# An attention and mixture-of-experts layer on eight cores: expert blocks divided at an expert boundary, empty lanes left out of gather and scatter, two weight chunks issued ahead of the gather

### What does this kernel compute?

```python
def reference(x, Wq, bq, Wk, bk, Wv, bv, Wo, bo, Wg, W1, W2, W3, bias):  # x: 4 x 2048 x 2048
    x = _layernorm(x + attention(x, Wq, bq, Wk, bk, Wv, bv, Wo, bo))  # 16 heads of 128, rotary
    # the second half, where the change acts: 8 experts, two of them for each token
    router_logits = x @ Wg.T
    routing_weights = sigmoid(router_logits)
    _, top_k_index = top_k(routing_weights + bias, 2)
    top_k_weights = take_along_axis(routing_weights, top_k_index, axis=1)
    top_k_weights = top_k_weights / top_k_weights.sum(axis=-1, keepdims=True)
    expert_w = einsum('tk,tke->te', top_k_weights, one_hot(top_k_index, 8))
    h1 = einsum('th,efh->tef', x, W1)          # W1, W3: 8 x 1024 x 2048, W2: 8 x 2048 x 1024
    h3 = einsum('th,efh->tef', x, W3)
    g = silu(h1) * h3 * expert_w[:, :, None]
    return _layernorm(x + einsum('tef,ehf->th', g, W2))
```

### What was edited?

The number of front blocks is no longer about half of all. It is the largest expert boundary that is at most 12 blocks from the front (fc_), or the number of blocks less 11 where that is more (fn_). A block from fn_ on goes to the slots of the back. Slots with no block then lie among the others of one parity, and load no weights. Lanes with no token had row 0 gathered and their result added to 128 spare rows of y_rows; now gather and scatter use one index list (sidx), where an empty lane is out of bounds and is skipped. The spare rows and their fill go. In the loop over slots from 2 on, weight chunks 0 and 1 of slot n+2 are issued before the gather of slot n+2, once the W1 product of slot n is done; before, they came right behind that gather, which waits for pe_xgT of slot n+1.

```diff
-DS_OH, DS_ONP, DS_END = 15, 47, 66
+DS_OH, DS_ONP, DS_END = 15, 50, 67
 NSEQ = 23
...
-    s_y = nc.dram_tensor("y_rows", [TL + 128, D], F32, kind="Internal").ap()
+    s_y = nc.dram_tensor("y_rows", [TL, D], F32, kind="Internal").ap()
...
-    gidx = nc.alloc_sbuf_tensor("gidx", [128, NSEQ], U32)
     sidx = nc.alloc_sbuf_tensor("sidx", [128, NSEQ], U32)
...
+    vl_ = at("vl_", 55 * K + 256, NSEQ, F32)
+    cf_ = at("cf_", 55 * K + 512, 8, F32)
+    fc_ = at("fc_", 55 * K + 544, 1, F32)
+    fn_ = at("fn_", 55 * K + 576, 1, F32)
...
-        v.tensor_scalar(u2_.ap(), A(en_, 7, 1), 2.0, None, ALU.mult).then_inc(sem.dve_step, 1)
+        v.scalar_tensor_tensor(cf_.ap(), en_.ap(), 12.5, en_.ap(), ALU.is_le,
+                               ALU.mult).then_inc(sem.dve_step, 1)
         v.wait_ge(sem.dve_step, 33)
         v.tensor_scalar(fr_.ap(), sq_.ap(), -1.0, 0.0, ALU.add,
                         ALU.max).then_inc(sem.dve_step, 1)
+        v.tensor_scalar(u2_.ap(), A(en_, 7, 1), 2.0, None, ALU.mult).then_inc(sem.dve_step, 1)
         v.wait_ge(sem.dve_step, 34)
+        v.tensor_reduce(fc_.ap(), cf_.ap(), AX.X, ALU.max).then_inc(sem.dve_step, 1)
+        v.wait_ge(sem.dve_step, 35)
+        v.tensor_tensor(fr_.ap(), fr_.ap(), sq_.ap(), ALU.add).then_inc(sem.dve_step, 1)
+        v.wait_ge(sem.dve_step, 36)
         v.tensor_scalar(od_.ap(), sq_.ap(), -2.0, u2_.ap(), ALU.mult,
                         ALU.add).then_inc(sem.dve_step, 1)
-        v.wait_ge(sem.dve_step, 35)
-        v.tensor_tensor(fr_.ap(), fr_.ap(), sq_.ap(), ALU.add).then_inc(sem.dve_step, 1)
         v.wait_ge(sem.dve_step, 37)
-        v.tensor_tensor(fr_.ap(), fr_.ap(), od_.ap(), ALU.min).then_inc(sem.dve_step, 1)
-        v.tensor_scalar(u2_.ap(), A(en_, 7, 1), 99.0, 15.0 - 16 * 99.0, ALU.mult,
-                        ALU.add).then_inc(sem.dve_step, 1)
+        v.scalar_tensor_tensor(fn_.ap(), A(en_, 7, 1), -11.0, fc_.ap(), ALU.add,
+                               ALU.max).then_inc(sem.dve_step, 1)
         v.wait_ge(sem.dve_step, 39)
-        v.scalar_tensor_tensor(sq_.ap(), fr_.ap(), u2_.ap(), fr_.ap(), ALU.is_ge,
-                               ALU.add).then_inc(sem.dve_step, 1)
+        v.tensor_tensor(od_.ap(), od_.ap(), fr_.ap(), ALU.subtract).then_inc(sem.dve_step, 1)
+        v.wait_ge(sem.dve_step, 41)
+        v.scalar_tensor_tensor(od_.ap(), sq_.ap(), fn_.ap(), od_.ap(), ALU.is_ge,
+                               ALU.mult).then_inc(sem.dve_step, 1)
+        v.wait_ge(sem.dve_step, 42)
+        v.tensor_tensor(sq_.ap(), fr_.ap(), od_.ap(), ALU.add).then_inc(sem.dve_step, 1)
         kte = tm2.ap().rearrange("p (k t) -> p k t", k=2)
...
-        v.tensor_scalar(u2_.ap(), A(en_, 7, 1), 17.0, None, ALU.max).then_inc(sem.dve_step, 1)
-        v.wait_ge(sem.dve_step, 50)
+        v.scalar_tensor_tensor(vl_.ap(), sn_.ap(), fn_.ap(), A(dcst, C_PAR, NSEQ), ALU.is_ge,
+                               ALU.is_equal).then_inc(sem.dve_step, 1)
+        v.wait_ge(sem.dve_step, 53)
...
-        v.wait_ge(sem.dve_step, 51)
-        v.tensor_scalar(sn_.ap(), A(dcst, C_SEQ, NSEQ), u2_.ap(), None,
-                        ALU.is_lt).then_inc(sem.dve_step, 1)
-        v.wait_ge(sem.dve_step, 56)
-        v.tensor_tensor(ne_.ap(), ne_.ap(), sn_.ap(), ALU.mult).then_inc(sem.dve_step, 1)
         v.wait_ge(sem.dve_step, 57)
+        v.tensor_tensor(ne_.ap(), ne_.ap(), vl_.ap(), ALU.mult).then_inc(sem.dve_step, 1)
...
-        v.wait_ge(sem.dve_step, 63)
-        v.tensor_copy(gidx.ap(), tok.ap()).then_inc(sem.dve_step, 1)
+        v.wait_ge(sem.dve_step, 65)
         v.tensor_tensor(sidx.ap(), sid.ap(), tok.ap(), ALU.add).then_inc(sem.dve_step, 1)
...
     def pool_gather(g, n, lim_x):
         g.indirect_dma_start(
-            xg.ap(), None, s_x1, bass.IndirectOffsetOnAxis(ap=A(gidx, n, 1), axis=0),
-            bounds_check=lim_x).then_inc(sem.gat, 16)
-
-    def pool_scatter(g, n, lim_y):
+            xg.ap(), None, s_x1, bass.IndirectOffsetOnAxis(ap=A(sidx, n, 1), axis=0),
+            bounds_check=lim_x, oob_is_err=False).then_inc(sem.gat, 16)
+
+    def pool_scatter(g, n, lim_x):
         g.wait_ge(sem.act_out, 4 * n + 4)
         if n > 0:
             g.wait_ge(sem.sca, 16 * n)
         else:
             g.wait_ge(sem.yst, 16 * 4)
-            g.wait_ge(sem.yso, 16 * 5)
+            g.wait_ge(sem.yso, 16 * 4)
         g.indirect_dma_start(
             s_y, bass.IndirectOffsetOnAxis(ap=A(sidx, n, 1), axis=0), ost.ap(), None,
-            bounds_check=lim_y, compute_op=ALU.add).then_inc(sem.sca, 16)
+            bounds_check=lim_x, oob_is_err=False,
+            compute_op=ALU.add).then_inc(sem.sca, 16)
...
         for n in range(2, NSEQ):
             if n + 2 < NSEQ:
-                g.wait_ge(sem.pe_xgT, 2 * (n + 2))
-                pool_gather(g, n + 2, lim_x)
                 g.wait_ge(sem.pe_h1, n + 1)
                 pool_weights(g, n + 2, 0, lims)
                 pool_weights(g, n + 2, 1, lims)
-            pool_scatter(g, n - 1, lim_y)
+                g.wait_ge(sem.pe_xgT, 2 * (n + 2))
+                pool_gather(g, n + 2, lim_x)
+            pool_scatter(g, n - 1, lim_x)
...
-        pool_scatter(g, NSEQ - 1, lim_y)
+        pool_scatter(g, NSEQ - 1, lim_x)
...
-        s.dma_start(s_y[TL:TL + 128, :], bo_b.ap()).then_inc(sem.yso, 16)
...
```

More of the change, by code:

```diff
@@ L808, in dve_slots @@
                         ALU.max).then_inc(sem.dve_step, 1)
+        v.tensor_scalar(u2_.ap(), A(en_, 7, 1), 2.0, None, ALU.mult).then_inc(sem.dve_step, 1)
         v.wait_ge(sem.dve_step, 34)
+        v.tensor_reduce(fc_.ap(), cf_.ap(), AX.X, ALU.max).then_inc(sem.dve_step, 1)
+        v.wait_ge(sem.dve_step, 35)
+        v.tensor_tensor(fr_.ap(), fr_.ap(), sq_.ap(), ALU.add).then_inc(sem.dve_step, 1)
+        v.wait_ge(sem.dve_step, 36)
         v.tensor_scalar(od_.ap(), sq_.ap(), -2.0, u2_.ap(), ALU.mult,
                         ALU.add).then_inc(sem.dve_step, 1)
-        v.wait_ge(sem.dve_step, 35)
-        v.tensor_tensor(fr_.ap(), fr_.ap(), sq_.ap(), ALU.add).then_inc(sem.dve_step, 1)
         v.wait_ge(sem.dve_step, 37)
-        v.tensor_tensor(fr_.ap(), fr_.ap(), od_.ap(), ALU.min).then_inc(sem.dve_step, 1)
-        v.tensor_scalar(u2_.ap(), A(en_, 7, 1), 99.0, 15.0 - 16 * 99.0, ALU.mult,
-                        ALU.add).then_inc(sem.dve_step, 1)
+        v.scalar_tensor_tensor(fn_.ap(), A(en_, 7, 1), -11.0, fc_.ap(), ALU.add,
+                               ALU.max).then_inc(sem.dve_step, 1)
         v.wait_ge(sem.dve_step, 39)
-        v.scalar_tensor_tensor(sq_.ap(), fr_.ap(), u2_.ap(), fr_.ap(), ALU.is_ge,
-                               ALU.add).then_inc(sem.dve_step, 1)
+        v.tensor_tensor(od_.ap(), od_.ap(), fr_.ap(), ALU.subtract).then_inc(sem.dve_step, 1)
[4 more added lines that the diff above has]
+        v.tensor_tensor(sq_.ap(), fr_.ap(), od_.ap(), ALU.add).then_inc(sem.dve_step, 1)
         kte = tm2.ap().rearrange("p (k t) -> p k t", k=2)
         for k, (src, dst) in enumerate(((pin, pk_), (sq_, nk_))):
-            v.wait_ge(sem.dve_step, 40 + 2 * k)
+            v.wait_ge(sem.dve_step, 43 + 2 * k)
             v.tensor_tensor(kte, oh_.ap().rearrange("p (k t) -> p k t", k=2),
@@ L826, in dve_slots @@
                             ALU.mult).then_inc(sem.dve_step, 1)
-            v.wait_ge(sem.dve_step, 41 + 2 * k)
+            v.wait_ge(sem.dve_step, 44 + 2 * k)
             v.tensor_reduce(dst.ap(), tm2.ap().rearrange("p (k e) -> p k e", k=16), AX.X,
                             ALU.add).then_inc(sem.dve_step, 1)
-        v.wait_ge(sem.dve_step, 44)
+        v.wait_ge(sem.dve_step, 47)
         v.tensor_tensor(sel.ap().rearrange("p (c n) -> p c n", c=16),
@@ L838, in dve_slots @@
                         ALU.is_equal).then_inc(sem.dve_step, 1)
-        v.wait_ge(sem.dve_step, 45)
+        v.wait_ge(sem.dve_step, 48)
         v.tensor_tensor(rhd.ap().rearrange("p (c f n) -> p c f n", c=16, f=5),
@@ L851, in dve_lists @@
                                ).then_inc(sem.dve_step, 1)
-        v.wait_ge(sem.dve_step, 48)
+        v.wait_ge(sem.dve_step, 51)
         nc3 = ncm.ap().rearrange("p (n e) -> p n e", n=NSEQ)
@@ L856, in dve_lists @@
                         ALU.is_ge).then_inc(sem.dve_step, 1)
-        v.wait_ge(sem.dve_step, 49)
+        v.wait_ge(sem.dve_step, 52)
         ex = A(dcst, C_EXP + 2, NSEQ)
         v.tensor_reduce(ex, nc3[:, :, 0:7], AX.X, ALU.add).then_inc(sem.dve_step, 1)
-        v.tensor_scalar(u2_.ap(), A(en_, 7, 1), 17.0, None, ALU.max).then_inc(sem.dve_step, 1)
-        v.wait_ge(sem.dve_step, 50)
+        v.scalar_tensor_tensor(vl_.ap(), sn_.ap(), fn_.ap(), A(dcst, C_PAR, NSEQ), ALU.is_ge,
+                               ALU.is_equal).then_inc(sem.dve_step, 1)
+        v.wait_ge(sem.dve_step, 53)
         v.tensor_tensor(ne_.ap()[:, 0:3:2], A(dcst, C_EXP, 5)[:, 2:5:2], A(dcst, C_EXP, 2),
@@ L869, in dve_lists @@
                         ALU.add).then_inc(sem.dve_step, 1)
-        v.wait_ge(sem.dve_step, 51)
```

(21 more changed lines are left out.)

### What did one profiled run look like?

One profiled execution on the slowest core, in us unless ns is written; L12 is line 12 of the kernel. 1 busy time (PEld: TensorE's weight loads), 2 busy tenths in 40 slices (PEclk: granted clock), 3 DMA queues, 4 the chain that ended last, 5 costly groups with the idle time before them and its releaser, 6 DMA issues.

```text
span 1786.4 us, 23991 instructions; the slowest of 8 cores (1731.3 to 1786.4 us)
## 1 busy us (share of the span) xinstructions
PE 1495.8 (84%) x8305; PEld 784.8 (44%) x8305; DVE 789.7 (44%) x1102; ACT 636.3 (36%) x845; POOL 327.9 (18%) x351
## 2 busy tenths in 40 slices
PE   4799999999999999999589919699959977859940
PEld 2445555555555555554135404244424433424410
DVE  0267777777777777777834441011101101101105
ACT  0145655566666655566522301111101111101114
POOL 4110000001000000101212313333313322313200
PEclk9899999999999999999889959899979988979975
DMA  9989999999999998899997596989998899998339
GB/s 115 186 122 117 119 120 116 124 116 117 119 122 117 118 121 103 103 108 136 195 201 231 170 187 125 161 231 218 310 242 173 229 287 229 291 247 165 60 71 352
DMA packets 70052, 298.16 MB, mean 167 GB/s; under 512 B 19376, under 2 KB 19504, under 8 KB 54192
## 3 DMA queue, kind: packets, MB, share of 16 engines
q0 software_dynamic: 62736, 254.45, 84.5%
q1 hardware_dynamic: 7200, 42.18, 6.6%
HBM read 630.10 MB, written 109.05 MB: 414 GB/s over the span
## 4 chain that ended last, share of the span: by engine, by line
PE 63%; DMA 24%; DVE 4%; issue 4%; ACT 2%; POOL 1%; another core or an unknown queue 1%; ACTq 0%; SPq 0%; DVEq 0%; POOLq 0%
PE pb L278 61%; DMA xg<-x_rows,gidx 13%; DMA y_rows<-ost,sidx 4%; DMA xT<-x_t 3%; DMA wqk<-wqk_t 2%; DVE acc L637 2%; DMA fy<-y_rows 1%; ACT ex L1011 1%; PE pb L496 1%; DMA w_b<-we_bf,widx 1%; DMA w_a<-we_t 1%; DVE mx L599 1%; PE pb L457 0%; POOL xT L1177 0%
## 5 line engine op out<-in xcount | busy, mean ns | idle before, releaser
L278 PE MATMUL pb<-xT,wqk 128*128 128x512 bf16 x1536 | 382.2, 383 | 37.9 <-DMA xT<-x_t 35.1
L1011 ACT ACTIVATE ex<-pb,mq 128x1024 bf16<-128x1024 f32 x256 | 284.9, 1114 | 290.4 <-PE pb L278 278.7
L637 DVE TENSOR_TENSOR acc<-acc,ex 128x1024 f32<-128x1024 f32 x224 | 282.3, 1260 | 110.8 <-ACT ex L1011 107.1
L278 PE MATMUL pb<-wv,xT 128*128 128x256 bf16 x2048 | 257.8, 276 | 1.4 <-ACT vbuf L979 1.3
L278 PEld LDWEIGHTS pb<-xT,wqk 128*128 128x128 bf16 x1536 | 150.5, 98 | 216.6 <-issue 44.0
L278 PEld LDWEIGHTS pb<-wv,xT 128*128 128x128 bf16 x2048 | 201.9, 99 | 60.2 <-issue 6.1
L1106 ACT ACTIVATE ost<-pb,gate 128x512 f32<-128x512 f32 x92 | 62.5, 687 | 388.5 <-DMA y_rows<-ost,sidx 242.2
L278 PE MATMUL pb<-w_a,xgT 128*128 128x512 bf16 x768 | 172.2, 383 | 2.9 <-DMA w_a<-we_bf,widx 2.7
L278 PE MATMUL pb<-w_b,xgT 128*128 128x512 bf16 x704 | 157.6, 383 | 15.9 <-DMA w_b<-we_bf,widx 15.9
L910 DVE COPY gT<-pb 128x1024 bf16<-128x1024 bf16 x23 | 15.9, 692 | 346.1 <-PE pb L521 291.1
L278 PE MATMUL pb<-ex,vbuf 128*128 128x512 bf16 x512 | 155.7, 386 | 7.8 <-ACT ex L1011 7.5
(11 more groups left out here) (158 smaller groups left out, 1415.5 us busy)
## 6 DMA issues: line engine op xcount, KB each, us to landing
we_bf<-we_t POOLq DMA_DIRECT2D x60, 1024.0 KB, 39.9
wqk<-wqk_t POOLq DMA_DIRECT2D x15, 1024.0 KB, 20.2
w_a<-we_t POOLq DMA_DIRECT2D x6, 2048.0 KB
w_b<-we_t POOLq DMA_DIRECT2D x6, 2048.0 KB
xT<-x_t POOLq DMA_DIRECT2D x32, 256.0 KB, 38.6
xT<-wo_t POOLq DMA_DIRECT2D x8, 1024.0 KB, 40.6
ybuf<-x_rows SPq DMA_DIRECT2D x8, 1024.0 KB, 10.7
y_rows<-ybuf SPq DMA_DIRECT2D x8, 1024.0 KB, 12.4
```

The source lines that it names most:

```text
L278: return t.matmul(o, lhsT, rhs, start=first, stop=last, skip_group_check=True)
L637: v.tensor_tensor(acc.ap(), acc.ap(), ex[i % 4].ap(), ALU.add).then_inc(sem.dve_acc, 1)
L1011: s.activation(ex[i % 4].ap(), pb[spair(h, kc)].ap(), AF.Exp, bias=mq[h % 2].ap(), scale=SCALE).then_inc(sem.act_exp, 1)
```

### What were the times without the change?

| | us |
|---|---|
| median of 3 runs | 1779.4 |
| lowest run | 1778.49 |
| the profiled execution, its own time | 1788.18 |
| its span on the slowest core, core 1 | 1786.4 |
| spans of cores 0 to 3 | 1776.0, 1786.4, 1785.0, 1756.3 |
| spans of cores 4 to 7 | 1758.3, 1749.5, 1764.3, 1731.3 |
| core 1: PE busy in the whole span | 1495.8 (84%) |
| core 1: last rows scattered, final layer norm begins | about 1736 |

### Did it help?

Faster: a run takes 3.1% less time than it did.

| | before | after |
|---|---|---|
| median of all runs, us | 1779.51 | 1740.28 |
| runs compared, us | 1778.49, 1779.40, 1779.61 | 1720.77, 1725.79 |
| ratio of the runs compared | | 0.9686, 95% interval 0.9652 to 0.972 |
| span of the profiled execution, slowest core | 1786.4 (core 1) | 1724.2 (core 2) |

One of the four runs before and two of the four after fell into a slower state of the chip, which both kernels show, and the median of 1740.28 us lies between the two kinds; all that follows goes by the other runs, in which the change is worth 3.1%, or 56 us.

What follows compares the result with a forecast made beforehand. The prediction took the slots to be bound by TensorE's work plus waits for one DMA queue, and a lower clock behind them. 1779 less 60 in the slots and 13 at the end gave 1706 us, range 1662 to 1745.

Steps and rivals of the forecast that it cites:

- 60 in the slots: Slots, 1072 to 1727 us: of over 130 us of queue freed, 60 us of waits come back, not 100.
- 13 at the end: End, DMA share 0.33: slots without a block scatter nothing, so two waits of about 9 us shrink, 13 us.
- waits for one queue: 23 slots on core 1: TensorE needs 508 of 655 us; the other 147 are queue waits and lower clock.
- 56 and half of that: Slots: empty lanes free 56 us of queue in 20 slots' scatters, about half as much in the gathers.
- skipped rows cost little: Queue: the packet count is the same where bytes differ, so skipped rows seem to cost little; no separate size.
- 84 us of queue for the lanes: Slots: 30% of the rows fall away; 56 us of queue for scatters, about half as much for gathers.
- The weight load that is no longer done twice: Core 1's slots: the new division avoids loading the middle expert twice, 12.58 MB, 55 us of queue at 227 GB/s.
- The earlier issue of two chunks: Slots: early weight chunks start 8 us sooner in each of six loads.
- The rival named in the forecast: Slots: gathers behind 4 MB more, empty lanes costing as much as full: 6 x 10 us added, 1839 us; slower, chance 0.03.
- The granted clock: Slots on core 1: time at a lower granted clock, counted with the queue waits in the 147 us.

### Why the forecast of a gain held, and why it was about a third too large

The kernel went from 1779.5 to 1740.3 us by the medians of all runs and by 56 us, ratio 0.9686, in the runs that can be compared (1778.5 to 1779.6 us before, 1720.8 and 1725.8 after); the forecast was 1706 us, 73 less, made of 60 in the slots and 13 at the end, with a range of 1662 to 1745.

**The main cause of the gain is the empty lanes that no longer go through the queue, and of these the scattered ones.** With the empty lanes gathered and scattered again and all else as after, the kernel took 1753.8 us, ratio 0.9873; with only their scatter put back it took 1754.3 us, ratio 0.9849; with the lanes left out as the only change to the kernel before, 1736.4 us, ratio 0.9808. From both ends the lanes are worth about 33 us of the 56; from the second the interval is 21 to 47 us. The gathered lanes count for little: with them alone put back two runs took 1726.4 and 1734.9 us, against 1720.8 and 1725.8 without, too few for a size, and TensorE's waits for the output buffer and for gathered rows, 53.2 us a core in the kernel after, became 53.8. With the scattered lanes put back they became 71.4.

**What bounds the slots.** The forecast said that TensorE needs 22.1 us a slot and that the rest is waits for one queue. That held. On core 2 the slots went from 654 to 600 us, all of TensorE's waits between 1065 and 1740 us from 139.8 to 94.3 us, and its busy time only from 528.6 to 522.5 us. Two of the waits are long: for gathered rows, and for the output buffer, which ScalarE may not fill before the last scatter has left it. The forecast had watched the gathers. With the lanes left out as the only change both waits fell, as a mean of the eight cores: for gathered rows from 56.8 to 40.2 us, for the output buffer from 39.0 to 24.8 us. By the two kernels with one kind of lanes put back it is nearly all the scattered lanes' doing, and they lengthened the wait for gathers too (50.3 to 60.7 us), since one queue carries both. That the wait for the output buffer all but vanished in the kernel after (2.9 us a core, 0.5 on core 2) is mostly the work of the new order, and the gathers paid for it (below). How long a scatter and a gather take from issue to landing shows in these lines for core 6, scatter before and after, then gather before and after:

```profile
DMA to landing us min/median/max: 8.6/16.8/31.7
```

```profile
DMA to landing us min/median/max: 2.8/9.5/31.3
```

```profile
DMA to landing us min/median/max: 4.3/15.9/49.4
```

```profile
DMA to landing us min/median/max: 2.1/12.9/37.5
```

With the lanes left out alone the medians are 14.9 us for the scatter and 13.8 for the gather, and with the new order as well 10.8 and 15.3: most of the fall in the scatter's median is the order's. The shortest times show the lanes. A scatter with an addition lands 8.6 us after its issue at the least when no lane is skipped and 2.8 us when all are; a gather 4.3 and 2.1. If these differences are queue time, the 896 empty lanes, seven transfers' worth, held 41 us of it in the scatters and 15 in the gathers. That is an estimate from these four figures; the forecast had put 56 and half of that. Its guess that skipped rows cost little held: 2.8 us stay of a scatter.

**The end.** That the last two waits of about 9 us would shrink by 13 us in all was right for core 2, where the two took 19.5 us before and 5.6 after. It was not right for every core: on cores 0, 4 and 6 the new division puts a block into the last slot, and the last scatter still takes 8.6 to 9.5 us, against 2.8 with the lanes left out alone.

**The step that failed is the size of the term for the slots**: 60 us were counted, and 42 came (56 less 14 at the end). The forecast set 84 us of queue for the lanes and 55 for the weight load, with early chunks besides, and let 60 come back. Each of the three gave less than such a share.

- *The empty lanes* gave about 19 us in the slots (33 less the 14 at the end), of their 84.
- *The weight load that is no longer done twice*, 12.58 MB and 55 us of queue, was counted for the slowest core. It went away on five cores. With the lanes out and the gather still issued first, the new division took 20 to 28 us off cores 0, 1, 4 and 6, and nothing off core 3 (1717.3 to 1718.8 us), and the kernel's time went from 1736.4 to 1724.6 us. With the chunks issued first as well, only core 1 still gained as much (24 us). On core 3 the second load of that expert came at slot 18, three slots behind the first one, with no other load left to come; on cores 0, 1, 4 and 6 the two loads of that expert came in neighbouring slots. What it cost with the gather first seems to follow from whether it meets another load, not from its bytes; no run moved a load by itself, so that is read from five cores and not shown. And core 2, where the new division moves no block, became one of the two slowest cores. The forecast had noted that core 2 was as slow without a doubled load, and it cut its sum for that, too little.
- *The earlier issue of two chunks*, 8 us in each of six loads, came to nothing beside the other two parts: with the old order put back the kernel took 1724.6 us, ratio 0.972 (0.9701 to 0.9739) beside 0.9686 (0.9652 to 0.972). As a mean of the eight cores the old order has TensorE waiting 19.8 us for the output buffer and 32.6 for gathers, the new one 2.9 and 50.3: 52.4 and 53.2 us together. On every core the first wait fell and the second rose. One core by itself came out up to 21 us worse or 19 us better, and on core 2 the sum hardly moved (73.4 and 72.7 us). Where the middle division keeps more loads, the order does seem to help a little: with the lanes out, it took the kernel from 1736.4 to 1727.2 us, by 9 us, which the intervals do not settle either.

Division and order together are worth 1.3%, or 23 us, when the lanes are all in (ratio 0.9873, interval 0.9848 to 0.9898), and each of them less than half of that when the other and the lanes' saving are there. A likely reason is that all parts free the same thing, room in the queue around an expert change, so that the last one finds less to give; no run shows that by itself. How the 23 us divide between the two with all lanes in was not tried. Core 2, which keeps its blocks under either division, shows that the order had a part: with the lanes in, its waits for gathers and output buffer fell from 117.0 to 88.0 us.

**The rival named in the forecast**, that a gather behind 4 MB more of weights lands late and makes the kernel slower, was half right. The delay is there: by the order alone TensorE's wait for gathers rose from 48.8 to 72.2 us on core 2, and from 32.6 to 50.3 us as a mean of the eight cores. The wait for the output buffer fell by as much, and skipped lanes do cost less than full ones, so nothing of 1839 us came about. The Trainium skill, page "DMA: Bandwidth & Descriptors", section "Two DMAs through the same engine are not ordered", says that descriptors of one queue on one DMA engine start in order, though they need not finish so. The traces agree with the first half: with the lanes out, the new order put two chunks of weights ahead of the gather, and on core 6 the gather's median time to landing rose from 13.8 to 15.3 us while the scatter's fell from 14.9 to 10.8. No run here bears on the second.

**The granted clock** of the long stretch of slots on core 2 rose from 0.90 to 0.93 along with the shorter waits. The forecast had put the time at a lower clock under the same head as the waits. Its part is small here: for the same matmuls TensorE was busy 6 us less (528.6 to 522.5) of the 54 that the slots lost.

### What carries over to other kernels?

Look for padding in an accumulating scatter first: here the empty 30% of the lanes cost more in the scatter of results than in the gather of inputs, which has half the bytes, or in a whole expert's weights loaded twice. When one queue carries everything, ask of a reorder which transfer will now stand behind, and add up both waits before and after, over all cores, since here 17 us of one became 18 us of the other. Where the slowest of several cores counts, work out for each core what a change does to it; a saving that misses one core, as the new division missed core 2, is lost to the metric beyond that core's time. And do not credit a vanished wait to one part of a change before each part has been tried: here the wait for the output buffer fell to almost nothing by the order, which brought no time that could be told beside the other parts, and most of the time came from the lanes.

### What did the runs show of the hardware that was not expected?

An indirect scatter of which all 128 lanes are out of bounds still takes 2.8 us from issue to landing, a gather 2.1 us (the shortest on core 6), and GpSimd spends as long on issuing it as on a full one (about 1.6 and 1.0 us). The queue's packets stay at 62,736 whether 254.45 or 230.87 MB are moved: a skipped lane seems to be counted as a packet with nothing in it. The span of one core moves by 24 us between executions of the same kernel on one chip (core 2 before, 1748.9 to 1772.5 us), that of core 7 by 41 (1723.2 to 1764.2), while the slowest of the eight moves by 3 us (1773.1 to 1776.3), so that a single core of a single profile says less than the metric does.
